# Attention kernel: the relative term of far key blocks as two more rows of the turned product

### What does this kernel compute?

```python
dist = jnp.arange(s)[:, None] - jnp.arange(s)[None, :]
dist = jnp.clip(dist, -MAX_REL, MAX_REL) + MAX_REL      # MAX_REL = 128
rel_pos = rel_emb[dist]
scores = jnp.einsum('bhqd,bhkd->bhqk', q, k)
scores = scores + jnp.einsum('bhqd,qkd->bhqk', q, rel_pos)
scores = scores / np.sqrt(HEAD_DIM)
attn = jax.nn.softmax(scores, axis=-1)
local_ctx = jnp.einsum('bhqk,bhkd->bhqd', attn, v)
```

### What was edited?

For an even item (query blocks 0 and 1) the key blocks 2 and 3 that lie more than one block ahead of the query block are no longer added by transposes. GpSimd puts the item's far term, split into a high part rounded to fp32r and the rest, into 16 more columns of `mx`; the transpose that turns the maxima turns them too; `mrow` has 24 rows instead of 8; three transfers instead of one carry them into rows 24, 25 and 26 of `qs`, against rows of -1, 1 and 1 in `ks`. The turned product takes 27 rows instead of 25 where the far term belongs; key block 2, which is far for query block 0 and near for query block 1, is done in two products of 128 columns. Odd items are as before, but for the height of `mrow`. Left out of the diff are lines that only count one more signal of `cleared` and the two more of `minus_in`.

```diff
--- before.py
+++ after.py
@@ -765,6 +765,7 @@
     SETS = H // HG
     PART = 3
     ROW = PART * HD
+    EXTRA = 3
     HALF = 2 * P
     PER = 2 * SETS
     ITEMS = B * PER
@@ -816,7 +817,7 @@
         rel = sb("rel", [P, RREL, 2, HG, S])
         junk = sb("junk", [P, 2, S], BF16)
         mx = sb("mx", [P, R2, P])
-        mrow = sb("mrow", [2 * HG, R2, P], F32R)
+        mrow = sb("mrow", [2 * HG * EXTRA, R2, P], F32R)
         probs = sb("probs", [P, 2, HG, 2, HALF])
         oc = sb("oc", [P, QPB, SETS, P])
         rden, gden, grden = sb("rden", [P, H, 1]), sb("gden", [P, 2, H, 1]), sb("grden", [P, 2, H, 1])
@@ -847,7 +848,8 @@
         rel_in = [ring(f"rel_in{i}", 64) for i in range(4)]
         s_done, max_done = ring("s_done", 2 * HG), ring("max_done", 2 * HG)
         m_turned, m_row = ring("m_turned", 1), ring("m_row", 1)
-        m_in = [ring(f"m_in{r}", 16) for r in range(R2)]
+        m_in = [ring(f"m_in{r}", 16 * (EXTRA if r == 0 else 1)) for r in range(R2)]
+        far_done = ring("far_done", 2)
         t_done, exp_done = ring("t_done", 2 * HG), ring("exp_done", 2 * HG)
         pv_done, oc_done = ring("pv_done", QPB), ring("oc_done", 1)
         o_turned, o_step = ring("o_turned", QPB), ring("o_step", 2 * QPB)
@@ -918,18 +920,27 @@
                 j, r, s, kp, hp = c, par_of(c), set_of(c), k // 2, k % 2
                 if k == 0:
                     m_ring, n = pair_ring(m_in, c)
-                    pe.wait_ge(m_ring.sem, m_ring.at(n, 16))
+                    pe.wait_ge(m_ring.sem, m_ring.at(n + 1, 0))
                     if c == 0:
-                        pe.wait_ge(minus_in.sem, 16)
+                        pe.wait_ge(minus_in.sem, 16 * EXTRA)
                 for i in range(2):
                     h = 2 * hp + i
                     exp_done.wait(pe, j, 2 * k + i - 1)
-                    rows = slice(32 * h, 32 * h + ROW + 1)
-                    q = qs[rows, r, s, HALF * half_of(c):HALF * (half_of(c) + 1)]
+                    near = slice(32 * h, 32 * h + ROW + 1)
+                    every = slice(32 * h, 32 * h + ROW + EXTRA)
+                    first = HALF * half_of(c)
                     for n in range(2):
                         kb = 2 * kp + n
-                        pe.matmul(ps_t[:, i, HALF * n:HALF * (n + 1)], ks[rows, r, s, kb * P:(kb + 1) * P], q,
-                                  start=(n == 0), stop=False, skip_group_check=True)
+                        if half_of(c) == 1 or kb < 2:
+                            pieces = ((near, 0, HALF),)
+                        elif kb == 2:
+                            pieces = ((every, 0, P), (near, P, HALF))
+                        else:
+                            pieces = ((every, 0, HALF),)
+                        for m, (rows, low, high) in enumerate(pieces):
+                            pe.matmul(ps_t[:, i, HALF * n + low:HALF * n + high], ks[rows, r, s, kb * P:(kb + 1) * P],
+                                      qs[rows, r, s, first + low:first + high], start=(n == 0 and m == 0), stop=False,
+                                      skip_group_check=True)
 
             def add_turned(c, k):
 
@@ -939,7 +950,7 @@
                         kb = 2 * kp + n
                         for l in range(2):
                             qb = 2 * half_of(c) + l
-                            if kb < qb - 1:
+                            if kb < qb - 1 or kb > qb + 1:
                                 continue
                             ins = pe.matmul(ps_t[:, i, HALF * n + P * l:HALF * n + P * (l + 1)],
                                             rel[:, c % RREL, l, 2 * hp + i, kb * P:(kb + 1) * P], ident[:],
@@ -997,6 +1008,8 @@
                 j, slot = c, (c - 1) % PER
                 b, e = coming(c - 1), leaving(c - 1)
                 pe.wait_ge(max_done.sem, max_done.at(j, 2 * HG))
+                if half_of(c) == 0:
+                    pe.wait_ge(far_done.sem, far_done.at(c // 2, 2))
                 m_row.wait(pe, j, 0)
                 if slot == 0 and b is not None:
                     pe.wait_ge(xT_done.sem, xT_done.at(b, 1))
...
@@ -1212,6 +1225,20 @@
                 heads = band.ap()[(2 * c + l) % 4].rearrange("p (h e) -> p h e", h=HG)
                 pool.dma_start(heads[:, :, PAD:HEADW], src[:, l]).then_inc(band_out[l].sem, 16)
 
+            def far_rows(c):
+
+                j, n = c, c // 2
+                m_turned.wait(pool, j, -1)
+                if c == 0:
+                    pool.wait_ge(cleared.sem, 7)
+                value = far[:, c % RREL].rearrange("p l h a -> p h l a")
+                high, low = (mx[:, c % R2, 2 * HG * x:2 * HG * (x + 1)].rearrange("p (h l a) -> p h l a", h=HG, l=2)
+                             for x in (1, 2))
+                pool.wait_ge(pad_done.sem, pad_done.at(j, 4))
+                pool.tensor_copy(high.bitcast(F32R), value).then_inc(far_done.sem, 1)
+                pool.wait_ge(far_done.sem, far_done.at(n, 1))
+                pool.tensor_tensor(low, value, high, ALU.subtract).then_inc(far_done.sem, 1)
+
             def fill_far(c):
 
                 j = c
@@ -1252,6 +1279,8 @@
                 if item(c + 3) is not None:
                     send_band(c + 3, 1)
                     fill_far(c + 3)
+                if item(c + 2) is not None and half_of(c + 2) == 0:
+                    far_rows(c + 2)
                 if item(c + 4) is not None:
                     send_band(c + 4, 0)
                 if coming(c) is not None:
@@ -1262,6 +1291,7 @@
                     pool.wait_ge(g_step.sem, g_step.at(b, 6))
                     pool.tensor_tensor(glob[:], glob[:], local[:], ALU.add).then_inc(mixed_done.sem, 1)
             pool.memset(glob[:, 0, :], -1.0).then_inc(cleared.sem, 1)
+            pool.memset(glob[:, 2, :], 1.0).then_inc(cleared.sem, 1)
             pool.memset(glob[:, 1, 0:HG * PAD], 0.0).then_inc(cleared.sem, 1)
             pool.memset(qs[:].rearrange("p r s n -> p (r s n)").bitcast(U32), 0).then_inc(cleared.sem, 1)
             pool.memset(ks[:].rearrange("p r s n -> p (r s n)").bitcast(U32), 0).then_inc(cleared.sem, 1)
@@ -1296,9 +1326,10 @@
                 j = c
                 sp.wait_ge(m_row.sem, m_row.at(j, 1))
                 m_ring, n = pair_ring(m_in, c)
-                at = (ROW * R2 + par_of(c)) * SETS * S + set_of(c) * S + HALF * half_of(c)
-                to = bass.AP(qs[:].tensor, at, [[32 * R2 * SETS * S, HG], [1, HALF]])
-                sp.dma_start(to.bitcast(F32), mrow[:, c % R2, :].bitcast(F32)).then_inc(m_ring.sem, 16)
+                for x in range(EXTRA if half_of(c) == 0 else 1):
+                    at = ((ROW + x) * R2 + par_of(c)) * SETS * S + set_of(c) * S + HALF * half_of(c)
+                    to = bass.AP(qs[:].tensor, at, [[32 * R2 * SETS * S, HG], [1, HALF]])
+                    sp.dma_start(to.bitcast(F32), mrow[2 * HG * x:2 * HG * (x + 1), c % R2, :].bitcast(F32)).then_inc(m_ring.sem, 16)
 
             def stack(c, half):
 
@@ -1328,9 +1359,10 @@
                     fetch_rel(c + 3, 1)
                 if coming(c) is not None:
                     stack(c, 1)
-            sp.wait_ge(cleared.sem, 4)
-            minus = bass.AP(ks[:].tensor, ROW * R2 * SETS * S, [[32 * R2 * SETS * S, HG], [1, R2 * SETS * S]])
-            sp.dma_start(minus.bitcast(F32), glob[:, 0, :]).then_inc(minus_in.sem, 16)
+            sp.wait_ge(cleared.sem, 5)
+            for x in range(EXTRA):
+                signs = bass.AP(ks[:].tensor, (ROW + x) * R2 * SETS * S, [[32 * R2 * SETS * S, HG], [1, R2 * SETS * S]])
+                sp.dma_start(signs.bitcast(F32), glob[:, 0 if x == 0 else 2, :]).then_inc(minus_in.sem, 16)
             for i in range(4):
                 heads = band.ap()[i].rearrange("p (h e) -> p h e", h=HG)
                 sp.dma_start(heads[:, :, 0:PAD],
...
@@ -1365,7 +1397,7 @@
                 dve.wait_ge(m_turned.sem, m_turned.at(j, 1))
                 m_ring, n = pair_ring(m_in, c)
                 m_ring.wait(dve, n, 0)
-                dve.tensor_copy(mrow[:, c % R2, :], misc[0:2 * HG, 0:P]).then_inc(m_row.sem, 1)
+                dve.tensor_copy(mrow[:, c % R2, :], misc[0:2 * HG * EXTRA, 0:P]).then_inc(m_row.sem, 1)
 
             def values_out(c):
 
...
```

More of the change, by code:

```diff
@@ L1157, in project @@
                     act.wait_ge(qlo_done.sem, qlo_done.at(b, 1))
-                    act.wait_ge(cleared.sem, 3)
+                    act.wait_ge(cleared.sem, 4)
                     spread(act, b, 1, (q_hi, q_hi, q_lo), qs, q_in)
@@ L1161, in project @@
                     act.wait_ge(klo_done.sem, klo_done.at(b, 1))
-                    act.wait_ge(cleared.sem, 4)
+                    act.wait_ge(cleared.sem, 5)
                     spread(act, b, 1, (k_hi, k_lo, k_hi), ks, k_in)
@@ L1351, in maximum @@
                     if c == 0:
-                        dve.wait_ge(cleared.sem, 6)
+                        dve.wait_ge(cleared.sem, 7)
                         dve.wait_ge(rel_cleared.sem, 6)
@@ L1405, in project @@
```

(4 more changed lines are left out.)

### What did one profiled run look like?

One profiled execution on the slowest core, in us unless ns is written; L12 is line 12 of the kernel. 1 busy time (PEld: TensorE's weight loads), 2 busy tenths in 40 slices (PEclk: granted clock), 3 DMA queues, 4 the chain that ended last, 5 costly groups with the idle time before them and its releaser, 6 DMA issues. The chain is left out here.

```text
span 2705.5 us, 49339 instructions
## 1 busy us (share of the span) xinstructions
PE 2103.0 (78%) x16104; PEld 1465.9 (54%) x16104; DVE 1546.5 (57%) x4196; ACT 1420.9 (53%) x2765; POOL 1126.4 (42%) x1594
## 2 busy tenths in 40 slices
PE   4556896721899999999999999999998766799560
PEld 3444675510556666666666666666665544577440
DVE  7564554533556666666666666666664655555341
ACT  3444564410466666666666657666673444566340
POOL 1655003475444443454444444444440355300456
PEclk9778998865699999999999999999998877999785
DMA  5244886632778777887777878787782114588562
GB/s 140 95 144 163 235 239 178 191 87 49 223 218 236 217 211 224 229 235 213 218 226 221 235 210 233 225 234 217 218 243 55 32 40 136 162 237 241 174 181 76
DMA packets 382770, 496.56 MB, mean 184 GB/s; under 512 B 43956, under 2 KB 316212, under 8 KB 382516
## 3 DMA queue, kind: packets, MB, share of 16 engines
q1 hardware_dynamic: 326644, 308.21, 43.0%
q0 software_dynamic: 53248, 184.07, 20.8%
q10 hardware_dynamic: 2624, 1.13, 0.2%
HBM read 252.56 MB, written 214.95 MB: 173 GB/s over the span
## 5 line engine op out<-in xcount | busy, mean ns | idle before, releaser
L1358 DVE CUSTOM_DVE_ANT_0 at_junk<-at_ps_s,at_rel 128x512 bf16<-128x512 f32 x1024 | 665.2, 688 | 285.7 <-PE at_ps_s L959 233.6
L1132 ACT ACTIVATE at_probs<-at_ps_t 128x512 f32<-128x512 f32 x1024 | 559.5, 597 | 113.9 <-PE at_ps_t L944 98.8
L1141 ACT COPY at_src<-at_ps_r 128x512 f32<-128x512 f32 x512 | 301.5, 589 | 421.2 <-PE at_ps_r L971 373.0
L944 PE MATMUL at_ps_t<-tab_ident,at_rel 128*128 128x128 f32 x3328 | 502.2, 292 | 0.0
L517 POOL DMA_INDIRECT ffn_zg<-rows_z,rows_home x256 | 247.6, 967 | 485.4 <-issue 395.4
L944 PEld LDWEIGHTS at_ps_t<-tab_ident,at_rel 128*128 128x128 f32 x3328 | 375.8, 147 | 72.1 <-issue 8.6
L718 DVE TENSOR_TENSOR ffn_h<-ffn_silu,ffn_ps_gate 128x512 f32<-128x512 f32 x248 | 170.3, 687 | 353.9 <-ACT ffn_silu L480 247.3
L507 POOL DMA_INDIRECT rows_x<-ffn_xe,rows_index x256 | 254.0, 992 | 261.5 <-ACT ffn_xe L459 185.1
L480 ACT ACTIVATE ffn_silu<-ffn_ps_mid 128x512 f32<-128x512 f32 x248 | 148.8, 600 | 388.9 <-PE ffn_ps_gate L319 242.6
L959 PE MATMUL at_ps_s<-at_ks,at_qs 24*128 24x512 f32 x1024 | 318.4, 518 | 35.6 <-DVE at_mx L1358 30.5
L985 PE MATMUL at_ps_v<-at_probs,at_v 128*32 128x256 f32 x4096 | 338.5, 403 | 0.2 <-ACT at_probs L1132 0.2
(11 more groups left out here) (196 smaller groups left out, 3431.9 us busy)
## 6 DMA issues: line engine op xcount, KB each, us to landing
at_band<-at_src POOLq DMA_DIRECT2D x256, 574.0 KB, 4.9
at_rel<-at_band SPq DMA_DIRECT2D x512, 143.5 KB, 3.8
ffn_w_expert<-rows_w SPq DMA_DIRECT2D x92, 768.0 KB
ffn_xg<-rows_x SPq DMA_DIRECT2D x92, 256.0 KB
rows_z<-ffn_y SPq DMA_DIRECT2D x92, 256.0 KB
rows_x<-ffn_zero SPq DMA_DIRECT2D x46, 256.0 KB
at_rel<-at_band SPq DMA_DIRECT2D x64, 128.0 KB, 3.3
at_rel<-at_band SPq DMA_DIRECT2D x64, 127.5 KB, 3.3
```

The lines of the kernel that those rows point to most:

```text
L944: ins = pe.matmul(ps_t[:, i, HALF * n + P * l:HALF * n + P * (l + 1)], rel[:, c % RREL, l, 2 * hp + i, kb * P:(kb + 1) * P], ident[:], sta ...
L1132: act.activation(probs[:, kp, 2 * hp + i].rearrange("p n q -> p (n q)"), ps_t[:, i, :], ACT.Exp).then_inc(exp_done.sem, 1)
L1141: act.copy(src[:, l, 2 * hp:2 * hp + 2, 0:BAND], ps_r[:, :, 0:BAND]).then_inc(qr_out.sem, 1)
L1358: dve.tensor_tensor_reduce(out=junk[:, i, :], in0=ps_s[:, i, :], in1=rel[:, c % RREL, l, h, :], scale=1.0, scalar=-3e38, op0=ALU.add, op1= ...
```

### How long did it take before?

| | |
|---|---|
| median of 3 runs | 2697.59 us (2687.95 to 2710.36) |
| the profiled execution's own time, its span | 2708.83 us, 2705.5 us |
| granted clock of TensorE, mean of the profiled execution | 0.879 |
| PE, PEld, DVE, ACT, POOL busy | 2103.0, 1465.9, 1546.5, 1420.9, 1126.4 us |
| transposes of `rel` into `ps_t` (L944), 128x128 f32 | x3328, 292 ns each, 502.2 us busy |
| turned product (L931), 25x256 | x2048, 300 ns each, 258.1 us busy |
| ACT: exponential (L1132), 128x512 | x1024, 597 ns each |
| ACT: copy of the band product (L1141), 128x512 | x512, 589 ns each |
| issue of the transfer `qs<-mrow` on SP (L1301) | x128, 554 ns median |

### What did the forecast say?

The prediction took TensorE to bound the attention stretch, busy 379.02 of 400 us. From 2698 us it took 90 for transposes and added 20 for narrow products, 15 for short steps and 5 for transfers: about 2648 us, range 2605 to 2686.

### Did it help?

Run time stayed within half a per cent, up by 0.34%.

The changed kernel takes 2719.05 us (median of 42 runs) against 2709.53 us before (42 runs): 1.0034 of the time before, interval 1.0017 to 1.0051. It is a little slower, where 2648 us was forecast.

What follows compares the result with a forecast made beforehand.

Steps and rivals of the forecast that it cites:

- Whatever TensorE no longer has to do shortens the stretch: Attention, about 1,350 of 2,705 us: TensorE is the limit, so less work shortens it until another engine or transfer ends the wait.
- 0.12 us for each of 768 transposes, 90 us: Even items in attention: 12 of 32 transposes go, each taking 0.12 us off TensorE's path, about 90 us saved.
- 20 us for narrow products, in case they run at a worse rate: Turned scores, block 2 cut in two: 256 more products at about 0.05 us, up to 0.15 us each; 20 us taken.
- 15 us for the four short steps in a row: Four steps with few transposes, about 1.6 us each, against ACT's about 1.7 us and scores awaiting DVE's maxima: 15 us.
- About 5 us for the two more transfers: Two more transfers of maxima's rows per even item, 0.55 us SP issue each, behind one TensorE sometimes awaits: about 5 us.
- The stronger danger named: Transfers late behind relative-band fetches, TensorE waiting over 1 us per even item, narrow products 40 us: about 2730 us; chance 0.06.
- Two small POOL operations, priced at nothing: Per even item; POOL works 181 of 400 us and finishes them long before the maxima are turned: no cost.

### Why was the prediction wrong?

The forecast was 2648 us, 50 us faster; measured were 2719.05 us against 2709.53, 0.34% slower. About 12 us of the miss is the starting point: three runs gave 2697.59 us for the kernel before, 42 runs 2709.53.

**Main cause.** The two more transfers of turned rows in each even item (an item of the first half of the queries) cost about 30 us where 5 were forecast, by making q late. They stand in SP's queue ahead of the next sequence's q at a place where the queue issues nearly without a gap; the pause of TensorE for q, once in each sequence, grew from 30.8 to 55.2 us in total. With those transfers alone added to the kernel before, it became 1.05% slower, 28 us; with them alone taken out of the changed kernel it took 2675.37 us instead of 2719.05, at a wait of 37.4 us, and 174 us at the low clock (1.2 instead of 2.4 GHz) instead of 236. In both the wait moved by 1.2 us in each sequence, the time of the two issues.

**Second cause.** Without those transfers the change was worth 30 us, not 55. In the attention of the two profiled executions it took about 50 us of TensorE's work out and gave 60 us back: 26 us as longer pauses and 34 us as a lower clock. Not all of the clock's fall comes with the wait for q.

**"Whatever TensorE no longer has to do shortens the stretch."** This held only in part. Taking away the transposes and nothing else gave 68 us, but largely by luck: the shorter steps moved DVE's normalising of the next sequence out of the way of POOL's filling of far keys, and that meeting, removed by itself from the kernel before, gives 53 us. Between two kernels without the meeting (the kernel before with the normalising one step earlier, and the kernel before without the transposes) they gave only 16 us, with an interval of some 25 us to either side: 56 us less work, but 14 us more idle (TensorE comes earlier to its waits) and 16 us more lost to the clock.

**"0.12 us for each of 768 transposes, 90 us."** Too large for what left the path. Work at full clock fell by 44 us with the transposes dropped alone, by 56 us between the two kernels without the meeting, and by 50 us in the changed kernel, where the sum of the work terms (90 less 20 for the narrow products) was 70. Idle times that are shorter than a matmul are hidden in busy time, so these sums are good to some 10 us.

**"20 us for narrow products, in case they run at a worse rate."** Their own length is small: 1168 us of work without them and 1174 with them, in two kernels that were close to equal otherwise (the changed kernel with key block 2 in one product, and with the normalising one step earlier). But between those two the low clock was 172 and 207 us, the attention 25 us longer and the time 27 us. The term's size was about right, its reason was not.

**"15 us for the four short steps in a row."** No run measured this term by itself. It stood for waits for the maxima, and those did not grow (27.4 to 20.2 us in the changed kernel). What the short steps did cost is in the 56 us of work instead of 90 and in the lower clock, and together that is more than 15.

**"About 5 us for the two more transfers."** This is the step that failed. It priced them by the waits of the turned product for `mrow`, and those hardly changed (9.5 to 12.1 us). The issue on SP was known, 0.55 us each, and the step never asked what stands behind it in the queue. The two transfers measured 28 us when added alone to the kernel before, and 39 us when taken out of the changed kernel. The stronger danger named, that the maxima come late behind the queue's fetches, had the right queue and the wrong victim.

**Two small POOL operations, priced at nothing.** No run separates them from the transfers that they feed; with them in and the two transfers out the kernel was still 30 us faster than before.

**The clock was in no term.** The rows gave 0.95 for the attention and the sum was made at that clock. It became 0.91, worth 34 us in the profiled pair, more than any term against the change in the sum. Slow stretches begin mostly right behind pauses of 1 us and more (26 of 34). Taking away only the pause that arises when the normalising meets POOL's filling made the kernel before 1.95% faster, 2658.19 us, with 27 us less of waits and the low clock down from 146 to 79 us.

**What stays open.** Eight of the 34 slow stretches have no such pause before them. Some lie behind four short steps in a row, and fewer transposes and narrow products each came with more low clock at nearly the same wait for q; what in those steps lowers the clock was not separated. And the steps' length decides whether normalising and filling meet: with the meeting removed from both kernels the change costs 1.6% instead of 0.34%, so that the smallness of the measured loss is luck in its turn.

### What carries over to other kernels?

Before adding a small transfer, read the issuing queue around the place: if it issues without a gap, the price is paid by whatever stands behind it, here an unrelated operand, and not by the new transfer's reader. When an engine near its limit is given less to do, look for its periodic waits first, and expect each microsecond of a longer pause to cost about twice if the clock falls behind such pauses (20 us more idle and 26 us more lost to the clock, for the two transfers alone). And compare a change with its surroundings moved a step: of the 68 us that dropping the transposes gave, about 50 were two other engines no longer meeting.

### What did the runs show of the hardware?

In the kernel before, 22 of 31 pauses of TensorE of 1 us and more were followed by matmuls at half speed, most of them pauses of about 2 us; in the changed kernel the granted clock behind a pause of 4.5 us was 0.56 for 7 us. It also fell with no such pause, to 0.75 over 6.3 us, behind four steps with two transposes each, and in 13 of 29 slow stretches of the changed kernel with the normalising moved. DVE's normalising of 128x128 f32, 0.34 us by itself, took up to 2.99 us while POOL issued a transfer and copied. A transfer of 4 KB held SP's queue for 0.55 us (the median of 128). Four issues of transfers on ACT held its next copy back for 3.08 us.
